# Ninth power as Exp(9 Ln x) on ScalarE, and the routed FFN's routing ahead of the angle stage's second logarithms

**Profile.** How to read it: one execution, slowest core, us unless ns; L and a number is a source line. 1 busy time by engine, 2 the same in 40 slices (tenths; PEclk the granted TensorE clock), 3 DMA queues, 4 the chain that set the end, 5 groups by cost and what they waited for, 6 DMA issues and landing times.

```text
span 1883.6 us, 17995 instructions
## 1 busy us (share of the span) xinstructions
PE 1425.1 (76%) x5036; PEld 704.1 (37%) x5036; DVE 1412.6 (75%) x2594; ACT 995.9 (53%) x1304; POOL 645.1 (34%) x407
## 2 busy tenths in 40 slices
PE   2388698878886988878885988878886889776723
PEld 1333522363223822354223822353224722452223
DVE  3546889858998589867998589867997589638921
ACT  2534656464657456475647456474647456355312
POOL 3000045224551245214551245214551246224321
PEclk9689779886998879986998879986997869786666
DMA  6000000010000100001000100001000100010001
GB/s 187 12 1 0 12 1 1 1 33 23 12 1 22 34 1 11 0 22 34 11 0 22 33 1 11 0 25 30 11 0 11 33 0 12 1 39 6 11 22 34
DMA packets 53321, 33.86 MB, mean 18 GB/s; under 512 B 7145, under 2 KB 50072, under 8 KB 53248
## 3 DMA queue, kind: packets, MB, share of 16 engines
q1 hardware_dynamic: 49152, 25.05, 4.8%
q0 software_dynamic: 4096, 8.05, 1.5%
HBM read 20.32 MB, written 13.11 MB: 18 GB/s over the span
## 4 chain that ended last, share of the span: by engine, by line
issue 37%; PE 32%; DVE 18%; POOL 5%; ACT 4%; DMA 3%; DVEq 1%; POOLq 0%; ACTq 0%
PE PS L1143 8%; PE PS L1164 5%; PE PS L1255 3%; PE PS L1172 3%; PE PS L1329 3%; PE PS L1337 3%; DVE hidden L925 2%; POOL slot_x L508 2%; PE PS L1127 2%; DVE bst L747 2%; DVE X L759 2%; PE PS L1151 2%; DMA XD<-slot_x 1%; PE PS L1185 1%; POOL XS L485 1%
## 5 line engine op out<-in xcount | busy, mean ns | idle before, releaser
L844 DVE TENSOR_TENSOR_SCAN wide<-wide,PS 128x1024 f32<-128x1024 f32 x256 | 584.4, 2283 | 30.5 <-ACT wide L576 19.8
L485 POOL TENSOR_TENSOR XS<-XS,wide 128x1024 f32<-128x1024 f32 x210 | 419.1, 1996 | 332.9 <-DVE clear_of L856 332.9
L1143 PE MATMUL PS<-XT,w1b_s 128*128 128x512 f32 x512 | 329.2, 729 | 0.0
L592 ACT ACTIVATE hidden<-PS,b_s 128x512 f32<-128x512 f32 x256 | 174.6, 682 | 267.3 <-DVE hidden L925 153.7
L576 ACT ACTIVATE wide<-DT,nega 128x1024 f32<-128x1024 f32 x256 | 289.7, 1138 | 34.8 <-DVE wide L844 33.6
L1164 PE MATMUL PS<-hidden,w2b_s 128*128 128x512 f32 x512 | 292.2, 658 | 11.4 <-DVE hidden L925 11.4
L925 DVE TENSOR_TENSOR hidden<-hidden,PS 128x512 f32<-128x512 f32 x256 | 170.1, 667 | 53.9 <-PE PS L1151 51.6
L1172 PE MATMUL PS<-bs3T,sel_bs 48*128 48x512 bf16 x512 | 180.2, 443 | 38.2 <-DVE wide L844 28.7
L1164 PEld LDWEIGHTS PS<-hidden,w2b_s 128*128 128x128 f32 x512 | 101.0, 205 | 152.2 <-issue 112.5
L1143 PEld LDWEIGHTS PS<-XT,w1b_s 128*128 128x128 f32 x512 | 87.4, 210 | 122.5 <-issue 89.4
L500 POOL TENSOR_TENSOR DT<-DT,hidden 128x1024 f32<-128x1024 f32 x16 | 37.6, 2356 | 256.3 <-DVE DT L1065 206.1
(11 more groups left out here) (187 smaller groups left out, 2378.7 us busy)
## 6 DMA issues: line engine op xcount, KB each, us to landing
X<-_attn_hidden_states_dram SPq DMA_DIRECT2D x8, 512.0 KB
XD<-slot_x SPq DMA_DIRECT2D x8, 512.0 KB, 4.0
slot_y<-Y SPq DMA_DIRECT2D x8, 512.0 KB, 3.2
out_dram<-Y SPq DMA_DIRECT2D x8, 512.0 KB, 3.2
w1d_s<-in_L_ffn_W_dram SPq DMA_DIRECT2D x1, 2048.0 KB
w2d_s<-in_L_ffn_W_dram SPq DMA_DIRECT2D x8, 256.0 KB
w1b_s<-in_L_ffn_W_dram SPq DMA_DIRECT2D x1, 1024.0 KB
w2b_s<-in_L_ffn_W_dram SPq DMA_DIRECT2D x8, 128.0 KB
```

The costliest lines, as they stand in the source:

```text
L485: g.tensor_tensor(out=YX[:, d, :], in0=first, in1=HS[:, k % N_H, :], op=ALU.add)\
L592: s.activation(HR[:, j % 2, :], PS[:, Z0 + j % 2, :], ACT.Relu, bias=b1_s[:, e, f:f + 1]).then_inc(sems["relu_done"], 1)
L844: v.tensor_tensor_scan(HS[:, k % N_H, :], dA[:, k % N_A, :], flat(PS[:, bank:bank + 2, :]), 0.0, ALU.mult, ALU.add)\
L1143: m.matmul(PS[:, Z0 + j % 2, :], w1b_s[:, e, f * P:(f + 1) * P], XT1[:, h * CH:(h + 1) * CH], start=True, stop=True).then_inc(sems["z_ps_d ...
```

**Old kernel.**

| | us |
|---|---|
| measured time, median of 3 runs (lowest, highest) | 1882.59 (1881.28, 1885.44) |
| profiled execution, its own time | 1885.43 |
| span in the profile | 1883.6 |
| TensorE busy | 1425.1 (76%) |
| VectorE busy | 1412.6 (75%) |
| ScalarE busy | 995.9 (53%) |
| GpSimd busy | 645.1 (34%) |

**Reference program.**

```python
# A, angle stage: 512 keys
s = clip(l2norm(layernorm(x)) @ l2norm(k_weight).T, -1 + 1e-6, 1 - 1e-6)
x = LN(x + l2norm(power(1 - arccos(s) / pi, 9) @ q_weight) + bias)
# B, FFN with 8 experts, all computed, gated by a top-2 softmax
x = LN(x + sum_e gate[e] * (relu(x @ W1[e] + b1[e]) @ W2[e] + b2[e]))
# C, state space block: xs, z = x @ W_in; conv of 4 taps; silu; softplus delta
#    16 states x 256 channels: h = h * exp(-A dt) + Bs ; y = sum(h) + D * xs ; (y * silu(z)) @ W_out
x = LN(x + C(x))
# D, routed FFN: top-1 of 8 experts, 128 slots each; tokens are placed by a cumulative count
x = LN(x + combine(gelu(dispatch(x) @ W1) @ W2))
```

**Change tried.** The second half of the power moves to ScalarE: after both Arctan passes it loads the table of Ln and Exp and computes, for each half, Ln(2/pi a + 1/2) and Exp(9 times that). The VectorE part `a_mix` goes. In the schedule the routing of D (`d_route`, `d_slots`) follows `d_turn` directly, ahead of both halves of `a_logs` and of `c_turn`.

```diff
@@ schedule
                 if has_a:
                     part("a_scores", a, 1)
-                    part("a_logs", a, 0)
                 if has_d:
                     part("d_turn", i)
+                    part("d_route", i)
+                    part("d_slots", i)
+                if has_a:
+                    part("a_logs", a, 0)
                 if has_c1:
                     part("c_turn", c1)
-                if has_d:
-                    part("d_route", i)
                 if has_a:
                     part("a_logs", a, 1)
-                if has_d:
-                    part("d_slots", i)
                 if has_c1:
                     part("c_in", c1)
@@ ScalarE, a_angle
                     for h in range(NC_):
                         act.wait_ge(sems["dlog_done"], raised("dlog_done", b, h + 1))
                         s.activation(L2[:, h], L1[:, h], ACT.Tanh, scale=0.25).then_inc(sems["aA"], 1)
-                        act.wait_ge(sems["aA"], raised("aA", b, 3 + 2 * h))
+                        act.wait_ge(sems["aA"], raised("aA", b, 3 + h))
                         s.activation(SC[:, h], L2[:, h], ACT.Arctan).then_inc(sems["atan_done"], 1)
+                    s.preload_act_table_set(LOG_EXP)
+                    for h in range(NC_):
                         act.wait_ge(sems["atan_done"], raised("atan_done", b, h + 1))
-                        s.activation(L1[:, h], SC[:, h], ACT.Square, bias=t2_bias[:, 0:1], scale=T2_SCALE)\
+                        s.activation(L2[:, h], SC[:, h], ACT.Ln, bias=half[:, 0:1], scale=2.0 / math.pi)\
                             .then_inc(sems["aA"], 1)
-                        if h == 0:
-                            act.wait_ge(sems["aA"], raised("aA", b, 4))
-                            s.activation(L2[:, h], L1[:, h], ACT.Square).then_inc(sems["t4_done"], 1)
+                        act.wait_ge(sems["aA"], raised("aA", b, 5 + h))
+                        s.activation(L1[:, h], L2[:, h], ACT.Exp, scale=TAU).then_inc(sems["bpow_done"], 1)
@@ VectorE
-                elif what == "a_mix":
-                    for h in (c,):
-
-                        if h == 0:
-                            dve.wait_ge(sems["t4_done"], raised("t4_done", b, 1))
-                        else:
-                            dve.wait_ge(sems["aA"], raised("aA", b, 6))
-                            step(v.tensor_tensor(out=L2[:, h], in0=L1[:, h], in1=L1[:, h], op=ALU.mult), "vA", b)
-                        step(v.tensor_tensor(out=L2[:, h], in0=L2[:, h], in1=L2[:, h], op=ALU.mult), "vA", b)
-                        v.scalar_tensor_tensor(out=L1[:, h], in0=SC[:, h], scalar=math.pi / 4, in1=L2[:, h],
-                                               op0=ALU.add, op1=ALU.mult).then_inc(sems["bpow_done"], 1)
```

More of the change, by code:

```diff
@@ L165, in build_layer_stack @@
         eps_l = sb("eps_l", [P, 1])
-        t2_bias = sb("t2_bias", [P, 1])
+        half = sb("half", [P, 1])
         rnb = sb("rnb", [P, 1])
@@ L200, in build_layer_stack @@
         D_AT, A_AT = 0, 8
-        T2_SCALE = 2.0 / math.pi * (2.0 / math.pi) ** 0.125
-        T2_BIAS = 0.5 * (2.0 / math.pi) ** 0.125
+        TAU = 9.0
         for name, n in (
             ("x_loaded", 16), ("out_stored", 16),
-            ("vA", 7), ("vB", 22), ("vC", 12), ("vD", 18),
+            ("vA", 4), ("vB", 22), ("vC", 12), ("vD", 18),
             ("aA", 8), ("aB", 1), ("aC", 3), ("aD", 1),
@@ L217, in build_layer_stack @@
             ("s_ps_done", 4), ("clip_done", 4), ("logs_done", 2), ("dlog_done", 2), ("atan_done", 2),
-            ("t4_done", 1), ("bpow_done", 2), ("xo_ps_done", 2), ("sqX_done", 2), ("yA_done", 1),
+            ("bpow_done", 2), ("xo_ps_done", 2), ("sqX_done", 2), ("yA_done", 1),
             ("x1T_ps_done", 2), ("x1T_done", 2), ("lgB_ps_done", 1), ("mB_done", 1), ("exB_done", 1),
@@ L788, in _ @@
             v.memset(eps_l[:, :], 1e-5)
-            v.memset(t2_bias[:, :], T2_BIAS)
+            v.memset(half[:, :], 0.5)
             v.memset(rnb[:, :], RN_BIAS).then_inc(setup_v, 1)
```

**Predicted.** In six full turns two nearly even chains, scatter and reload against ScalarE's queue, were taken to bound TensorE's slot transposes. +17 there, -5 in the opening turns and perhaps -1 without angle stage gave +11: 1893.5 us, range 1885 to 1902.

**Outcome.** New time over old: 1.0068, so slower.

The changed kernel takes 1897.37 us (median of 4 runs, 1896.48 to 1899.05) beside 1881.93 us for the kernel before (median of 4): ratio of the runs 1.0068, 95% interval 1.0048 to 1.0089 (the quotient of the two medians, 1.0082, lies inside it). It is slower, by more than the +11 us of the forecast and inside its range.

The account below looks back on a forecast made before the run.

Parts of the forecast that it names:

- The VectorE operations that go free nothing: Full turns: five wide VectorE operations, 2.29 us each, leave a stretch where VectorE then idles 17.9 us; no time gained.
- The power adds 2.95 us to ScalarE: ScalarE, full turns: three squares go (6 us), four logarithm or exponential passes (1.9 each) and a table load (1.28) come.
- The new order adds about 3.2 us of waiting to ScalarE: ScalarE, full turns: waits for transposes behind the scores, later for the other turn's behind the routing mask; about 3.2 us.
- The z copies hold the slot transposes back, +2.8 us a turn: TensorE, full turns: z copies end near 826.8, so slot transposes move from 824.09 to about 826.9, FFN likewise; +2.8.
- The scatter's indices come about 4 us earlier, so the slots would be there near 820 instead of 824: Routed FFN's slots, full turns: scatter indices come about 4 us earlier, so the slots would be there near 820.
- the other outcome that the prediction named: Full turns: z copies don't hold transposes, scatter's 4 us arrive in all six; about 1853 us; faster by over 0.2%: 0.10.
- Each of the two opening turns (no routed FFN) gives 2.6, because the second mixing no longer waits for VectorE: Two opening turns: the second mixing, which waited for VectorE, comes about 2.6 us earlier each; -5 together.
- The turn without an angle stage gives 1: The one turn lacking an angle stage: perhaps -1 us.
- The sum: Whole kernel: +17 in six full turns, -5 in the opening turns, perhaps -1 without angle stage; +11, 1893.5 us.
- its +17: Six turns with both angle stage and routed FFN: +2.8 us each at slot transposes, first mixing and FFN; +17 in all.

**Why the prediction came out, and which of its steps did not.**

The forecast was a slower kernel, 1893.5 us (+11) between 1885 and 1902; 1897.37 was measured.

**Main cause.** The change is slower because two delays of ScalarE, each of which fits or all but fits into the time for which TensorE waits for the routed FFN's slots anyway, do not fit together. In the program TensorE waits for all four of ScalarE's copies of z out of PSUM before it turns the slots (the slot transposes); two of the four banks are those that it then writes. With the new order alone the kernel measured a ratio of 0.9992 (0.9974 to 1.0009); with the power on ScalarE alone 0.9962 (0.9945 to 0.9979); with both 1.0068 (1.0048 to 1.0089). In the trace ScalarE is 4.1 us late at its table load and 3.1 us more at the z copies, 7.2 together; TensorE's slot transposes had 3.7 us to spare (z copies done at 820.37, transposes begun at 824.09 when the slots were there) and so come 3.6 us later, the FFN 3.4 us. Over the six full turns the FFN's delays add up to 20 us.

**"The VectorE operations that go free nothing": right.** VectorE works 90.7 us less, and its idle time ahead of the sums of squares grew from 17.9 to 30.1 us a turn (before and after):

```profile
848.53 0.69 DVE L996 TENSOR_REDUCE ms<-SQ 128x4 f32<-128x512 f32 x1 [17.91 <-ACT SQ L659]
```

```profile
858.83 0.69 DVE L984 TENSOR_REDUCE ms<-SQ 128x4 f32<-128x512 f32 x1 [30.11 <-ACT SQ L658]
```

**"The power adds 2.95 us to ScalarE": right**, 3.07 measured. An exponential, logarithm or square over 2048 elements takes 1.9 to 2.0 us each, and the second table load 1.28; the logarithm starts 1.29 us after the load began. The Trainium skill (ScalarE: Activation LUTs, "What ACT_TABLE_LOAD costs") says that functions cost the same per element and puts a switch at about 1283 ns of loading and 1380 ns of draining. The trace agrees with the first and with the load, but not with the drain: the Arctan ahead of the load ends at 823.41, the load starts at 823.43, and the logarithm at 824.72, 1.31 us behind the Arctan's end.

**"The new order adds about 3.2 us of waiting to ScalarE": right in kind, too small.** It is 4.1. (The prediction's two additions to ScalarE, 2.95 and 3.2, also put the end of the z copies at 826.5 and not at the 826.8 that it went on with.) ScalarE waits 1.76 us for D's transposes behind the scores and 1.74 + 0.26 us for those of the row that enters block C, which stand behind the routing mask on TensorE; the remaining 0.35 us is not split up. With those other transposes moved ahead of the routing, the stretch from the short stage's output product to the product for delta, in which the routed FFN lies, fell from 72.14 to 69.33 us, against 68.73 before, although that kernel's total, 1.0090, did not fall: TensorE's clock stayed at half speed longer in the long stages, which together took 13.6 us more.

**"The z copies hold the slot transposes back, +2.8 us a turn": right, measured +3.6**, and +3.4 at the FFN. With the z copies alone moved forward the transposes started 4.2 us earlier but the FFN only 0.9, since ScalarE's slot copies came next: the wall is its whole queue, not the banks of z alone.

**"The scatter's indices come about 4 us earlier, so the slots would be there near 820 instead of 824": wrong.** The step took the earlier index for an earlier end. Counted from the second scores, the first of the eight scatters started 4.05 us earlier, and the last ended only 0.78 us earlier (26.03 instead of 26.81). GpSimd's first and last scatter before, VectorE's second subtraction before, then the same engines in the changed kernel:

```profile
807.74 1.02 POOL L508 DMA_INDIRECT slot_x<-X,put_i  x1 [0.56 <-issue]
...
817.76 1.02 POOL L508 DMA_INDIRECT slot_x<-X,put_i  x1 [0.31 <-issue]
```

```profile
803.54 2.29 DVE L980 TENSOR_TENSOR wide<-wide 128x2048 f32<-128x2048 f32 x1 [0.29 <-ACT wide L640]
```

```profile
810.58 2.55 POOL L506 DMA_INDIRECT slot_x<-X,put_i  x1 [0.56 <-issue]
813.43 1.00 POOL L506 DMA_INDIRECT slot_x<-X,put_i  x1 [0.30 <-issue]
814.74 2.94 POOL L506 DMA_INDIRECT slot_x<-X,put_i  x1 [0.30 <-issue]
...
823.87 1.02 POOL L506 DMA_INDIRECT slot_x<-X,put_i  x1 [0.30 <-issue]
```

```profile
809.95 2.28 DVE L979 TENSOR_TENSOR wide<-wide 128x2048 f32<-128x2048 f32 x1
...
814.54 2.29 DVE L979 TENSOR_TENSOR wide<-wide 128x2048 f32<-128x2048 f32 x1 [2.31 <-ACT wide L638]
```

Two scatters take 2.55 and 2.94 us instead of about 1.0; both start inside one of VectorE's wide subtractions and end 0.9 us behind it. The order of before had both subtractions done by 805.83, ahead of the first scatter. In the turn without an angle stage, where VectorE has no such subtraction, the first three scatters of the changed kernel take 1.02, 1.00 and 0.98. So the other outcome that the prediction named, 1853 us by slots that come 4 us earlier in every turn, was not open: their load is issued only 0.8 us earlier (27.27 us from the second scores instead of 28.05), and with the z copies moved out of the way the transposes, released by the slots, started 0.6 us earlier than in the kernel before.

**"Each of the two opening turns (no routed FFN) gives 2.6, because the second mixing no longer waits for VectorE": half right.** The first gave 2.8 (transposes of X at 83.89 instead of 86.66). The second gave nothing: its first mixing, counted from the scores, started at 33.27 instead of 32.17, and was released by the z copies again.

```profile
204.00 9.58 PE L1243 MATMUL PS<-qw,wide 128*128 128x128 f32 x64 [11.62 <-ACT ZS L678]
```

The step looked at the second mixing only and overlooked that the z copies it had found for the full turns hold this one as well. The gain of the first was gone at the start of the full turns (354.29 after, 354.11 before); the long stage just before ran at a mean granted clock of 0.79 instead of 0.83. "The turn without an angle stage gives 1" was 2.0 at its slot transposes.

**The sum.** In the profiled executions the full turns start 0.2 us later, the six of them take 16.8 more, and everything behind them takes 3.5 less, together +13.5; the prediction had -5, +17 and -1. So its +17 was met with some luck. The stretch with the routed FFN grew by 3.3 to 3.6 us in five turns, more than the 2.8 forecast, but by only 0.9 in the sixth, where the kernel before already took 71.28 us with its output product at 5.67 us instead of 3.74; the six long stages together took 1.3 less. The prediction had no term for the granted clock, which shows in the long stage ahead of the full turns (1.6 us longer, at 0.79 against 0.83) and in that slower output product.

**What to carry to other kernels.**

Before work is moved to an engine that "has time", look where its queue next releases the bottleneck and how many microseconds of slack that hand-over has (here 3.7): of two delays that each fit or nearly fit, what exceeds it together is paid for (here the two made 7.2, and the transposes came 3.6 later). A part moved ahead in a schedule common to all engines also moves the waits of engines that have no work in it: here ScalarE inherited a wait for a routing mask that it never reads. And a shorter stage is not yet a shorter kernel: compare the granted clock of the stages behind it.

**What the runs showed that was not expected.**

- Scatters issued from GpSimd took 2.55 and 2.94 us instead of about 1.0 when they started inside a 2.28 us subtraction of two SBUF operands on VectorE. The Trainium skill (SBUF — State Buffer, "Who interferes with whom") says that a `tensor_tensor` with both inputs in SBUF contends with GpSimd's reads; the trace agrees, with 1.0 us against 2.55 and 2.94. The same section infers that a `tensor_tensor` doesn't hold up the descriptor generation of a DMA; for these scatters the measured times say otherwise. Beside the convolution's `scalar_tensor_tensor`, which also reads two operands in SBUF, most scatters took about 1.0 (in the kernel before those at 811.74 and 813.07 us took 1.02 each), and no run here moved the subtractions alone, so the cause is not shown.
- With the z copies moved forward, TensorE waited 4.34 us ahead of the FFN in one turn and its first 16 matmuls then took 3.78 us instead of 1.95, at a granted clock of 0.65 over the window, between the levels of 1.2 and 2.4 GHz; after a wait of 2.83 us in another turn they took 2.05. The six turns of that kernel fall into these two groups.
- With the same work, the long stage has two lengths in these kernels, about 142.9 and 145.7 us, according to whether the clock is back at 2.4 GHz about 48 or 54 us behind the start of the product for delta.
